# Three rows of the second transform inside the last up/gate unit, the scale row loaded behind the last scatter, and the second half of the tokens 24 rows behind the first

## What was changed

Rows 0, 1 and 2 of the first half (`early`) are put into the gate part of the last unit, ahead of its matmuls 4, 8 and 12, on banks 6 and 7, with all three copies on VectorE. The loop skips those rows. The load of the scale row (`ws_dp`, 1 MB) is issued on SyncE behind the last scatter and the first four residual loads, where before it was issued right at the end of the up/gate stage. `ffn_end` moves from `i == 4` to `i == 6`. In the pass `c == 0` the second half runs 24 rows behind the first, where before it ran 16 behind; the other passes keep 16.

```diff
--- before.py
+++ after.py
@@ -726,6 +726,7 @@
         for b_ in range(4):
             free[b_] = exp_done
         free[4], free[5] = o_free
+        LAG2 = 3
         gsl_free, av_free, b1_free = [None, None], [None, None], [None] * 4
         b1_tok = [None] * 4
         pend = deque()
@@ -770,6 +771,21 @@
                     bt[hf][g * 64 + c: g * 64 + c + 1, :].rearrange("a (j t) -> a j t", j=IC),
                     b1[s_][g * 64:(g + 1) * 64, :]), f"b1{s_}", 16)
 
+        def bts(hf, j, lo=0, hi=HT):
+            return bt[hf][:, j * HT + lo: j * HT + hi]
+
+        ev = [[None] * IC, [None] * IC]
+
+        def early(j):
+
+            bk = 6 + j % 2
+            p.w(pe, b1_tok[0], b1_tok[1], free[bk])
+            t_ = p.inc(mm(bank(bk), st2[:, :], bts(0, j), True, True), "pe")
+            p.w(dv, t_)
+            ev[0][j] = free[bk] = p.inc(dv.tensor_copy(bts(0, j), bank(bk)), "dv")
+
+        for j in range(LAG2):
+            insert[(len(order) - 1, 16 + 4 + 4 * j)].append(lambda j=j: early(j))
         wd_tok, wd_free = [None] * NPIECE, [None] * NPIECE
         wd = [vb(O_WD[k % 6], 4096) for k in range(NPIECE)]
 
@@ -825,8 +841,6 @@
 
 
         wrow = vf(O_WROW, E)
-        p.w(sy, ffn_pe)
-        wrow_tok = p.inc(sy.dma_start(wrow, ws_dp[:, :]), "wrow", 16)
         wmf = wmt[:, :].bitcast(F32)
         hr = [vf(O_UN + i * 2 * K1, HT) for i in range(4)]
         hr4 = [vf(O_UN + t * K1, CH_W[4]) for t in range(NT)]
@@ -843,11 +857,11 @@
             hr_tok[k] = p.inc(sy.dma_start(dst, scr_h1[t][:, CH_E[c]:CH_E[c] + CH_W[c]]),
                               name, 16)
 
-        end_ffn = ()
+        end_ffn, wrow_tok = (), None
 
         def ffn_end():
 
-            nonlocal end_ffn
+            nonlocal end_ffn, wrow_tok
             stage1(*pend.popleft(), acc_free, 4 + n2[0] % 4)
             n2[0] += 1
             end_ffn = [("dv", p.n["dv"]), ("pe", p.n["pe"]), ("ac", p.n["ac"]), *b1_tok]
@@ -855,9 +869,7 @@
                 wd_load(k, ffn_pe, *b1_tok)
             for k in range(4):
                 hr_load(k)
-
-        def bts(hf, j, lo=0, hi=HT):
-            return bt[hf][:, j * HT + lo: j * HT + hi]
+            wrow_tok = p.inc(sy.dma_start(wrow, ws_dp[:, :]), "wrow", 16)
 
         n2 = [0]
 
@@ -950,8 +962,7 @@
             h2_free[k % 4] = [st, h2_stats(t, c, dst, t_)]
 
         kept = {}
-        LAG2, SKEW = 3, 16
-        ev = [[None] * IC, [None] * IC]
+        SKEW = 16
         late, later, loads = deque(), deque(), deque()
 
         def group(c, g, f):
@@ -971,16 +982,17 @@
                     loads.append(k + 6)
 
         for c in range(4):
-            lag = LAG2 if c == 0 else 0
-            for i in range(IC + SKEW + lag):
-                if (c, i) == (0, 4):
+            lag, skew = (LAG2, SKEW + 8) if c == 0 else (0, SKEW)
+            for i in range(IC + skew + lag):
+                if (c, i) == (0, 6):
                     ffn_end()
                 if c == 0:
                     for hf in range(2):
-                        if 0 <= i - SKEW * hf < IC:
-                            ev[hf][i - SKEW * hf] = second(hf, i - SKEW * hf)
+                        j = i - skew * hf
+                        if 0 <= j < IC and ev[hf][j] is None:
+                            ev[hf][j] = second(hf, j)
                 for g in range(2):
-                    f = i - lag - SKEW * g
+                    f = i - lag - skew * g
                     if 0 <= f < IC:
                         group(c, g, f)
                 if late:
```

## The computation

```python
n = SU_ug.shape[0]
x = input.reshape(-1, n)
x = fwht(x * SU_ug) / SCALE
x_up = x @ W_up.T * (Wscale_ug[:INTER] * SCALE)      # INTER = 8192
x_gate = x @ W_gate.T * (Wscale_ug[INTER:] * SCALE)
x = jax.nn.silu(x_gate) * x_up
x = fwht(x * SU_dp) / SCALE                          # length 8192
x = x @ W_down.T * (Wscale_dp * SCALE)               # 8192 -> 2048
```

## Where the time went without the edit

| what | value |
|---|---|
| time, median of 3 runs | 2060.16 us (2060.13 to 2060.26) |
| time of the profiled execution | 2060.93 us |
| its span, slowest core (core 6) | 2059.9 us |
| spans of the 8 cores, core 0 to 7 | 2051.8, 2059.2, 2052.3, 2058.0, 2058.4, 2052.7, 2059.9, 2052.4 us |
| mean granted TensorE clock of the cores | 0.995 to 0.998 |
| TensorE busy in the span | 2016.6 us (98%) |
| VectorE, ScalarE, GpSimd busy | 529.4, 489.3, 248.1 us |
| the chain of waits that ended last | PE 96%, DMA 2%, DVE 1% |

### One profiled run, no edit

The page is one execution under the profiler, slowest core; times in us unless marked ns, Lnnn a source line. Parts: engine busy times, 40 slices in busy tenths (PEclk is TensorE's granted clock), DMA queues, the critical chain, the costliest instruction groups (busy, mean ns, idle before and its releaser), DMA issues.

```text
span 2059.9 us, 30341 instructions; the slowest of 8 cores (2051.8 to 2059.9 us)
## 1 busy us (share of the span) xinstructions
PE 2016.6 (98%) x11760; PEld 1044.4 (51%) x11760; DVE 529.4 (26%) x1086; ACT 489.3 (24%) x639; POOL 248.1 (12%) x611
## 2 busy tenths in 40 slices
PE   7999999999998999999999999999999999999998
PEld 2444466666664444444444444444444754444457
DVE  0111134434455321121212121122213530303034
ACT  1011188888883000100001000100002410000002
POOL 2000033333331000000000000000000000000001
PEclk9999999999999999999999999999999999999999
DMA  9894123333324454454454544545445653647367
GB/s 151 135 161 76 42 68 74 78 74 73 80 58 81 79 98 94 88 100 85 95 97 85 100 90 91 101 81 98 94 87 98 110 113 71 154 82 163 67 159 246
DMA packets 90812, 204.90 MB, mean 99 GB/s; under 512 B 11568, under 2 KB 51504, under 8 KB 85680
## 3 DMA queue, kind: packets, MB, share of 16 engines
q0 software_dynamic: 33392, 140.69, 38.8%
q1 hardware_dynamic: 57280, 62.27, 10.6%
HBM read 293.26 MB, written 23.07 MB: 154 GB/s over the span
## 4 chain that ended last, share of the span: by engine, by line
PE 96%; DMA 2%; DVE 1%; issue 0%; ACT 0%; POOL 0%; DVEq 0%; SPq 0%; ACTq 0%; POOLq 0%
PE PS L181 96%; DMA AR<-WkT 1%; DMA AR<-AR 1%; DVE AR L538 0%; DVE AR L494 0%; DVE AR L380 0%; POOL AR L221 0%; DVE AR L595 0%; ACT AR L447 0%; DVE stat L505 0%; ACT AR L1038 0%; DVE rcp L487 0%; DVEq L96 0%; DVE AR L285 0%; DVE AR L764 0%
## 5 line engine op out<-in xcount | busy, mean ns | idle before, releaser
L181 PE MATMUL PS<-AR 128*128 128x512 bf16 (+4 forms) x11296 | 1972.1, 334 | 23.3 <-DMA AR<-WkT 15.4
L181 PEld LDWEIGHTS PS<-AR 128*128 128x128 bf16 x11296 | 1005.6, 98 | 964.6 <-issue 50.4
L447 ACT ACTIVATE AR<-PS,negc 128x1024 bf16<-128x1024 f32 (+7 forms) x384 | 324.2, 865 | 87.8 <-PE PS L181 71.4
L809 ACT ACTIVATE AR<-PS,sgate 128x512 bf16<-128x512 f32 x128 | 88.0, 687 | 825.5 <-PE PS L181 825.5
L813 DVE SCALAR_TENSOR_TENSOR AR<-PS,scombo,AR 128x512 bf16<-128x512 f32 x128 | 96.1, 751 | 445.4 <-ACT AR L809 445.4
L764 DVE CAST AR<-PS 128x512 bf16<-128x512 f32 x128 | 88.5, 691 | 270.9 <-PE PS L181 270.9
L660 POOL DMA_DIRECT2D AR<-WupT x64 | 34.1, 533 | 841.0 <-PE PS L181 841.0
L461 POOL TENSOR_TENSOR AR<-AR,maskb 128x128 bf16<-128x128 bf16 x256 | 111.0, 435 | 163.2 <-ACT AR L447 120.8
L1030 ACT ACT_TABLE_LOAD x1 | 1.3, 1283 | 345.3 <-DVE mv L1028 345.3
L917 DVE TENSOR_TENSOR a_b<-PS,AR 128x512 f32<-128x512 f32 (+1 forms) x16 | 9.5, 621 | 271.7 <-PE PS L181 270.2
L285 DVE TENSOR_TENSOR AR<-PS,AR 128x512 bf16<-128x512 f32 x32 | 21.6, 689 | 212.7 <-PE PS L181 143.1
(11 more groups left out here) (69 smaller groups left out, 334.5 us busy)
## 6 DMA issues: line engine op xcount, KB each, us to landing
AR<-WupT POOLq DMA_DIRECT2D x64, 512.0 KB, 5.1
AR<-WgateT POOLq DMA_DIRECT2D x64, 512.0 KB, 8.7
AR<-WdownP POOLq DMA_DIRECT2D x32, 1024.0 KB, 9.3
AR<-AR SPq DMA_DIRECT2D x256, 64.0 KB, 5.0
AR<-xkv POOLq DMA_DIRECT2D x6, 2048.0 KB, 22.2
AR<-WqT POOLq DMA_DIRECT2D x16, 512.0 KB, 6.9
AR<-xtok SPq DMA_DIRECT2D x16, 512.0 KB, 3.4
scr_h<-AR SPq DMA_DIRECT2D x32, 256.0 KB, 2.3
```

The costliest lines, as they stand in the source:

```text
L181: return pe.matmul(o, lhsT, rhs, start=start, stop=stop, skip_group_check=True)
L447: et = p.inc(ac.activation(ebuf[:, :, cs:], sps[:, :, cs:], AF.Exp, bias=negc[:, 0:1], scale=INV_SQRT_D), "ac")
L809: at = p.inc(ac.activation(gsl[k], bank(2 + k), AF.Silu, bias=0.0, scale=sgate[:, c:c + 1]), "ac")
```

## A guess before measuring

TensorE was taken to bound the kernel but for two waits before the down projection. Core 6 gains 1.2 + 2.7 + about 1.8 us, core 3 1.2 + 1.8 + 0.2; the metric gains about 4.9, to 2055.3 us (2053.6 to 2057.8).

## On the chip

About level: a run takes 0.19% less time than it did.

The changed kernel takes 2056.81 us, where the kernel before took 2060.56 us beside it: ratio 0.9981, 95% interval 0.9974 to 0.9989, so 3.9 us (0.19%) less, with 2.3 to 5.4 us inside the interval. Some executions run, whatever the kernel, with one die at a lower granted clock and take up to 18% longer: these two medians are over all executions, while the ratios, their intervals and the times of the experiments leave the longer ones out. The spans of the profiled execution (2056.66 us) run from 2050.8 to 2055.6 us, and core 2 is the slowest.

The account below looks back on a forecast made before the run.

Parts of the forecast that it names:

- the first wait: TensorE between up/gate and down projection, waiting for VectorE's copy of the first row: 1.7 us cut to about 0.5.
- favoured case: Whole kernel's time: faster by over 0.2%, given a chance of 0.62.
- the second wait and the dip behind it: Before the down projection's second half, core 6: scatter wait of 2.7 us and clock loss of about 1.8 should go.
- a late core whose clock had not fallen: Core 3, at clock 1.00: gains 1.2 + 1.8 and some 0.2 us, from 2058.0 to 2054.8; core 3 or 4 sets the end.
- the slowest core: Core 6, whose clock fell: gains 1.2 + 2.7 + about 1.8, some 5.7 us, to 2054.2.
- The way to the slow side: Down projection's second half: weight piece 2 late for row 32, stall and clock dip give 2062 us; slower's chance 0.03.

## Afterwards

### Why the prediction was right in its main part and missed the first wait

The prediction said 2055.3 us (2053.6 to 2057.8), a gain of 4.9 us; measured were 2056.81 us and a gain of 3.9 us by the ratio 0.9981. Its favoured case, faster by more than 0.2%, was missed narrowly, at 0.19%, with an interval that reaches to both sides. The interval of the gain, 2.3 to 5.4 us, holds the 4.9 us too, so what the sum got right and wrong is read below from the traces and not from the time.

**The main cause of the gain is the wait for the last scatter, with the clock that fell behind it.** Before, TensorE idled 0.9 to 2.7 us there, and on two cores the granted clock dropped afterwards. In the changed kernel no core waits there, and the clock stays at 1.00. The length from the last SiLU to a core's end shows it: 483.5 to 486.8 us before, 482.1 to 482.3 us with the change less its early rows (the later scale row, the distance and the last unit's Hadamard matmul two iterations later), so 1.2 to 4.7 us by core. This step of the prediction, that the second wait and the dip behind it go, held.

**Either edit does it alone.** Two edits aimed at that wait: the scale row's load put behind the scatter, and the second half of the tokens 24 rows behind the first. The early rows were kept in the three kernels that follow. With the scale row behind the scatter and the old distance of 16 rows the longest wait was 0.31 us and the time's ratio to the kernel before 0.9982. With the scale row ahead of the scatter and 24 rows there was no wait, ratio 0.9983. With neither, waits of 1.5 to 2.8 us came back and the ratio was 0.9996. The prediction counted both edits for one term and could not go wrong by which; nor did it say that one of them was spare.

**The term that was mis-sized is the first wait.** The prediction held that after the last unit TensorE waits for the copy of row 0 behind the last product, and that three rows done early would cut the 1.7 us to 0.5 us, worth 1.2 us. The copy did leave the path, but a second barrier stood just behind it. The down projection's accumulators for token tiles 2 and 3 lie in bank 1, which holds the last unit's up result until VectorE's last product has read it. The wait became 1.41 us, and the step was worth 0.3 us. Three measurements show it: without the early rows the length from the last SiLU to the end is 0.3 us longer, the three moved row matmuls taken off; with the banks taken in the order 0, 2, 1, 3 the wait of 1.41 us falls to 0.22 us and that length by 1.1 us; and that order of banks without early rows gives nothing (1.68 us of wait, the same length). With that order the early rows are worth 1.2 to 1.3 us, which is what the prediction gave them: its price was right and the bank was not in its list. The 0.9 us missed here is nearly the 1.0 us by which the gain was set too high. Where the chain of the kernel before ran through the copy, it hid the bank, which came free some 0.6 us earlier.

**Which core sets the end.** The prediction priced a late core whose clock had not fallen and let it set the new time, at 2054.8 us, and not the slowest core, whose drop would have promised 5.7 us. That was right in kind (the spans that it priced, 2059.9 and 2054.8 us, make a gain of 5.1 us and not 4.9). Late cores without a fall of the clock had 484.4 and 484.8 us left behind the last SiLU before, against 481.9 us after with the moved rows counted in, and so gained 2.5 and 2.9 us, the slowest one 4.9 us; the longest span after is 2055.6 us, 0.8 us over the priced one, about the 0.9 us of the first wait. The difference between early and late cores arises before this stage and stays: the last SiLU of the changed kernel starts between 1569.5 and 1574.4 us.

**The way to the slow side did not come.** It was that weight piece 2 would arrive late beside the scale row. The four weight loads took 13.8 to 34.1 us to land on the slowest core, but they start 10.4 us behind the last SiLU, where it was 14.3 us before, and in the 300 us behind it no core waits for weights.

**Why the scatter was slow.** The scale row's 1 MB went out on the same SyncE queue first. Before, it landed 13.5 us after its issue at 1573.02, and the scatter behind it landed at 1586.82, within half a microsecond. With the row behind it the two scatters took 4.5 to 5.4 us on the eight cores, with the row alone put back ahead of them 5.2 to 8.0 us. So the row's place slowed them. Why, is not shown: the order on the queue and the sharing of the 16 DMA engines could both do it. Nor is it shown why, with the row ahead in both, the scatter of core 6 took 9.05 us in the kernel before and 7.87 us with only the early rows added. The Trainium skill's page "DMA: Bandwidth & Descriptors", section "Queues, rings and completion order", says that descriptors are consumed in ring order on each engine; the landings of both transfers within half a microsecond agree with it, but do not prove it.

### What to carry to other kernels

When an edit takes away the waiter that a profile names, look at once for what frees next: list everything the next instruction needs (data, weights, its own accumulator bank) with the time each comes free, since the second may be only tenths of a microsecond behind. A bank handed from one stage to the next belongs to that list, and the first bank a new stage writes should be the one the old stage released longest ago. A large load that nobody needs soon goes behind a small transfer that someone waits for on the same queue; in this kernel that alone did what eight more rows of distance did. And where cores differ, price the change on the core that will be slowest afterwards.

### What the runs showed of the hardware that was not expected

The length of a wait did not tell whether the clock falls behind it. In the kernel with the early rows, but with the scale row's load and the distance as before, cores 1 and 3 waited 2.35 and 2.26 us for the scatter, kept clock 1.00, and had 483.8 and 483.7 us left behind the last SiLU. Cores 4 and 5 waited 2.34 and 2.21 us, got 0.89 on average over the 15 us around the end of the wait, and had 485.8 us left: 2 us more for the same wait. Cores 1 and 4 of that kernel, each with its wait and the 10 us around the wait's end:

```profile
1585.44 0.38 PE L181 MATMUL PS<-AR,st 128*128 128x512 bf16 x1 [2.35 <-DMA AR<-AR]
1583.00:1593.00 10.00, 7.65 (x58) 5.56 (x58) 4.84 (x7) 4.20 (x8) 2.12 (x4) 1.00 0.48 82
...
1583.00 0.38 PE L181 MATMUL PS<-AR,st 128*128 128x512 bf16 x1 [2.34 <-DMA AR<-AR]
1580.00:1590.00 10.00, 7.44 (x44) 4.74 (x43) 3.60 (x6) 3.51 (x6) 2.12 (x4) 0.83 0.61 116
```

In the kernel before, waits of 2.40 and 1.79 us went without a fall, and one of 2.00 us had one. The Trainium skill's page "TensorE: Matmul & The Clock Gate", section "Part 1: The HAM clock gate (the "warmup" mystery)", gives the clock gate an idle state of 1.2 GHz and a busy one of 2.4 GHz, and says that what a start costs varies between runs of the same kernel. The 0.50 seen in one stretch is the lower of these; the spread here lies between cores of one execution, of which the page does not speak. What decides between a fall and none is not shown. So a wait of about 2.3 us cost, against the 481.2 us of a core that did not wait, about 2.5 us on two cores and 4.5 us on two others. In the profiled executions of both kernels with this wait the slowest core was one that paid for the clock as well.
